# Four mixture-of-experts layers: unit order at the layer ends, work ahead of the gates, and the form of the recurrence

## The edit

1. Each layer's units get an explicit order: at both ends two units of the first half of the tokens, then two of the second; in between as before. Adds to x, sigmoid, y, router and (layers 0 and 2) routing go by halves, in two banks for the logits.
2. Layer 1 does gate and up products of units 0 to 3 ahead of its gates, and keeps their four products in a tile of its own; layer 2 takes the shared expert's two chunks (four units) first, whose gate is one.
3. `y_lo` no longer shares the bytes of `yT`, so its subtraction no longer waits for the router.
4. The recurrence: a forward scan, times (1 - d)(1 + d) on ScalarE without the last position, then a backward scan over that, which yields both directions in one; the present token's weight is added by GpSimd (two additions and one product a segment in place of six operations) or by TensorE in layer 0. The time-reversed copies of the keys are dropped. In layers 1 to 3 the backward scans of a segment and its quotient stand in the same pair of units.
5. Exponents of layers 1 to 3 move from VectorE to GpSimd. The two-way softmax becomes two sigmoids. Loops over units are written out.

```diff
+def unit_order(n):
+    inner = [(j, h) for j in range(2, n - 2) for h in range(2)]
+    return [(0, 0), (1, 0), (0, 1), (1, 1)] + inner + [(n - 2, 0), (n - 1, 0), (n - 2, 1), (n - 1, 1)]
...
+AHEAD1 = 4
+SHARED2 = 4
+FIRST2 = [E, E + 1] + list(range(E))
-SUMS = 6
-NOWS = 2
+SUMS = 3
+NOWS = 1
...
-            for l in range(1, LAYERS):
-                exponent(l)
-                decays(l)
-            route_top2(0, 1)
+            for l in range(1, LAYERS):
+                decays(l)
+            route_top2(0, 0, 2)
+            route_top2(0, 1, 4)
...
-                for n, (out, src) in enumerate(((nf[:, par, :], ekv), (nb[:, par, ::-1], ekvr),
-                                                (df[:, par, :], ek), (db[:, par, ::-1], ekr))):
-                    v.tensor_tensor_scan(out, dec, seg(src, s), 0.0, ALU.mult, ALU.add).then_inc(scan_step, 1)
+            def forward(l, s, par):
+                for side, src in enumerate((ekv, ek)):
+                    v.tensor_tensor_scan(fwd[:, par, side, :], dec, seg(src, s), 0.0,
+                                         ALU.mult, ALU.add).then_inc(fwd_step, 1)
+            def backward(l, s, par, between=None):
+                dve.wait_ge(scaled, g + 1)
+                for side in range(2):
+                    v.tensor_tensor_scan(both[:, par, side, ::-1], dec, fwd[:, par, side, ::-1], 0.0,
+                                         ALU.mult, ALU.add).then_inc(back_step, 1)
...
+            def scale(l, s, par):    # ScalarE
+                act.wait_ge(fwd_step, 2 * (SEGS * l + s) + 2)
+                fn(fwd[:, par, :, 0:T - 1], fwd[:, par, :, 0:T - 1], ACT.Copy,
+                   scale=gain[:, l, bass.ds(s, 1)]).then_inc(scaled, 1)
...
             def sums(l, s, par):    # GpSimd
-                ...
-                tt(df[:, par, :], df[:, par, :], now_d[:, :], ALU.add).then_inc(sum_step, 1)
+                tt(now_n[:, :], seg(euk[:, l], s), seg(kv, s), ALU.mult).then_inc(sum_step, 1)
+                own_wait(back_step, 2 * g + 1)
+                pool.wait_ge(sum_step, n + 1)
+                tt(both[:, par, 0, :], both[:, par, 0, :], now_n[:, :], ALU.add).then_inc(sum_step, 1)
+                own_wait(back_step, 2 * g + 2)
+                tt(both[:, par, 1, :], both[:, par, 1, :], seg(euk[:, l], s), ALU.add).then_inc(sum_step, 1)
...
-            scans(1, 0, 0)
-            over_pairs(dve, E, weigh_input, last_peeled=True)
+            forward(1, 0, 0)
+            for q, (e, h) in enumerate(f0.order):
+                ...
+                if q == 2 * f0.n - 1:
+                    x_add(f0, 0)
+                if q % 2:
+                    quotient(1, s, s % 2)
+                else:
+                    if s + 1 < SEGS:
+                        forward(1, s + 1, (s + 1) % 2)
+                    backward(1, s, s % 2)
+            y_mult(1, 0)
+            x_add(f0, 1)
...
+            router(1, routers[:, 1], E, 0, logit_bank[0])    # TensorE
+            gate1(0)
+            router(1, routers[:, 1], E, 1, logit_bank[1])
+            up1(0)
+            gate1(1)
+            up1(1)
             ...
-            gated(f1, 1, True, lambda j: j + E, lambda: turn_gates(1))
+            for q in range(2, AHEAD1):
+                gate1(q)
+                up1(q)
+            turn_gates(1, 0)
+            turn_gates(1, 1)
+            pe.wait_ge(gT_ready, 4)
+            spread1(0)
+            gate1(AHEAD1)
+            up1(AHEAD1)
+            for q in range(1, AHEAD1 + 1):
+                spread1(q)
+                down1(q - 1)
...
+            router(2, routers[:, 2], E, 0, logit_bank[0])
+            gate2(0)
+            router(2, routers[:, 2], E, 1, logit_bank[1])
+            for q in range(1, SHARED2):
+                gate2(q)
+                down2(q - 1)
+            turn_gates(2, 0)
+            turn_gates(2, 1)
```

More of the change, by code:

```diff
@@ L212, in __init__ @@
                 self.n = chunks
+                self.order = unit_order(chunks)
+                self.at = {unit: q for q, unit in enumerate(self.order)}
                 self.w_in = [sem(f"{name}_w_in{n}") for n in range(3 if name == "f2" else 2)]
@@ L318, in _ @@
                              zrow[:, :].unsqueeze(1).broadcast_to([P, group, XW])).then_inc(xs_zero, 16)
[L320 to L330, removed]
-                else:
[L332 to L337, removed]
+            for j in range(E):
+                if j >= 2:
+                    sp.wait_ge(f0.h_used, f0.free(j - 2))
+                sp.dma_start(wring[:, j % 2, 0:KC * C], t["we"][j * P:(j + 1) * P, :]).then_inc(f0.w_in[j % 2], 16)
+            for j in range(CH1):
+                if j < 2:
+                    sp.wait_ge(f0.h_used, f0.free(E - 2 + j))
+                else:
+                    sp.wait_ge(f1.w_lo, max(split_at[j - 2, "u"], split_at[j - 2, "d"]))
+                sp.dma_start(wring[:, j % 2, :], t["w_l1"][j * P:(j + 1) * P, :]).then_inc(f1.w_in[j % 2], 16)
             sp.wait_ge(f1.w_lo, 2 * f1.n)
@@ L405, in add_bias, with turn_gates @@
-            def add_bias(l, b):
-                pe.wait_ge(bias_split, 1)
[L408 to L420, removed]
+            def turn_gates(l, half):
+                pe.wait_ge(gate_split, gate_part[l, half])
+                for n in range(TT // 2):
+                    last = nc.tensor.transpose(ps_gates[half][:, n * P:(n + 1) * P],
+                                               g3[:, half * TT // 2 + n, :], identb[:, :])
+                last.then_inc(gT_ps, 1)
@@ new lines, in add_bias, with spread @@
+            def add_bias(l, b, h, start):
+                pe.wait_ge(bias_split, 1)
+                pe.wait_ge(gT_ready, 2 * l + h + 1)
+                for c in range(KC):
+                    for part in range(3):
+                        mm(quarter(ps_acc, c, h), biasp[:, b, part, c * P:(c + 1) * P],
+                           gT[:, h * HALF:(h + 1) * HALF], start=start and part == 0, stop=False)
+            def spread(f, q, row, h, lead=0):
+                if q > lead:
+                    pe.wait_ge(f.p_ready, q - lead)
+                mm(ps_w[:, :], sel[:, row, :], gT[:, h * HALF:(h + 1) * HALF], start=True, stop=True).then_inc(f.w_done, 1)
@@ L425, in add_terms @@
                     pe.wait_ge(m_step, QUOT * (g - 1))
[L426 to L432, removed]
+                for side, now in enumerate((seg(eukv, g), seg(euk[:, 0], g))):
+                    pe.wait_ge(back_step, 2 * g + side + 1)
+                    if side == 0:
+                        pe.wait_ge(sum_step, NOWS * g + NOWS)
+                    for n, term in enumerate((both[:, par, side, :], now)):
+                        last = mm(ps_mix(g, par)[:, side * T:(side + 1) * T], ident[:, :], term,
+                                  start=(n == 0), stop=(n == 1))
                 last.then_inc(sum0, 1)
@@ L436, in _ @@
             pe.wait_ge(in_const, 16 * 11)
-            router(0, routers[:, 0], E)
-            turn_gates(0)
+            for h in range(2):
+                router(0, routers[:, 0], E, h, logit_bank[h])
+            turn_gates(0, 0)
             pe.wait_ge(gT_ready, 1)
             spread(f0, 0, 0, 0)
[L443 to L460, removed]
@@ L535, in _ @@
-            router(1, routers[:, 1], E)
+            add_bias(0, 0, 0, True)
+            for q, (e, h) in enumerate(f0.order):
+                if q == 1:
+                    turn_gates(0, 1)
+                    add_bias(0, 0, 1, True)
+                if q + 1 < 2 * f0.n:
+                    spread(f0, q + 1, *f0.order[q + 1])
+                if h == 0:
+                    pe.wait_ge(f0.w_in[e % 2], 16 * (e // 2) + 16)
+                pe.wait_ge(f0.h_ready, q + 1)
+                for c in range(KC):
+                    for k in range(KC):
+                        last = mm(quarter(ps_acc, c, h), wring[:, e % 2, k * C + c * P:k * C + (c + 1) * P],
+                                  hid0[:, q % 2, k, :], start=False, stop=(k == KC - 1 and e == E - 1))
+                last.then_inc(f0.h_used, 1)
@@ new lines, in project @@
+            def project(f, l, ps, off, q):
+                j, h = f.order[q]
+                if h == 0:
+                    pe.wait_ge(f.w_hi, split_at[j, "u"] if f is f1 else j + 1)
+                    pe.wait_ge(f.w_lo, split_at[j, "u"] if f is f1 else j + 1)
+                if j == 0:
+                    pe.wait_ge(y_hi_ready, 4 * l - 2 + 2 * h)
+                for n, (w, y) in enumerate(((w_hi, y_hi), (w_lo, y_hi), (w_hi, y_lo))):
+                    if j == 0 and n == 2:
+                        pe.wait_ge(y_lo_ready, 4 * l - 2 + 2 * h)
+                    for k in range(KC):
+                        last = mm(ps[:, :], w[:, j % 2, off + k * P:off + (k + 1) * P], quarter(y, k, h),
+                                  start=(n == 0 and k == 0), stop=(n == 2 and k == KC - 1))
+                return last
@@ new lines, in gate1, with up1, spread1, down1 @@
+            def gate1(q):
```

(200 more changed lines are left out.)

619 lines of the change are left out of this document (264 added, 355 removed).

## What the kernel has to compute

```python
def _bi_wkv(r, k, v, w, u, time_emb):
    tf = sigmoid(sum(time_emb, axis=-1))[:, None, None]
    decay = exp(-exp(w))[None, :] * (0.5 + 0.5 * tf[:, :, 0])
    ek = exp(minimum(k, 30.0)); ekv = ek * v
    def step(carry, x):
        a, b = carry
        a = a * decay + ekv_t; b = b * decay + ek_t
        ...
    _, (nf, df) = lax.scan(step, init, (ekv_t, ek_t))
    _, (nb, db) = lax.scan(step, init, (ekv_t, ek_t), reverse=True)
    euk = exp(minimum(u + k, 30.0))
    num = nf + nb - ekv + euk * v
    den = df + db - ek + euk
    return sigmoid(r) * (num / maximum(den, 1e-08)) * (0.8 + 0.2 * tf)
# y = _bi_wkv(x, f, f, ...); x = x + ffn(y), four times
# layer 0: top 2 of 8 experts, gate[e] * (y @ We[e] + be[e])
# layer 1: top 2 of 8, dropped beyond a capacity by rank; comb[e] * ((silu(y @ Wg) * (y @ Wu)) @ Wd)
# layer 2: top 2 of 8, gelu experts, plus a shared gelu expert that has no gate
# layer 3: top 4 of 60, silu experts, plus a shared expert behind a sigmoid gate
```

## The kernel as it stood

| | before |
|---|---|
| median of three runs | 700.63 us |
| profiled execution, time | 698.5 us |
| its span in the trace | 696.7 us |
| mean granted TensorE clock | 0.934 |
| PE busy | 582.1 us (84%) |
| VectorE (DVE) busy | 533.1 us (77%) |
| ScalarE (ACT) busy | 264.8 us (38%) |
| GpSimd (POOL) busy | 334.9 us (48%) |

### Profiler output for the unedited kernel

How to read it: one execution, slowest core, us unless ns; L and a number is a source line. 1 busy time by engine, 2 the same in 40 slices (tenths; PEclk the granted TensorE clock), 3 DMA queues, 4 the chain that set the end, 5 groups by cost and what they waited for, 6 DMA issues and landing times. The chain is left out here.

```text
span 696.7 us, 10086 instructions
## 1 busy us (share of the span) xinstructions
PE 582.1 (84%) x2549; PEld 425.9 (61%) x2564; DVE 533.1 (77%) x984; ACT 264.8 (38%) x558; POOL 334.9 (48%) x339
## 2 busy tenths in 40 slices
PE   0675589987988898699989998798999989999980
PEld 0454233355766666455547447798898879878860
DVE  5999899977999997469996711686787767767738
ACT  5200400043232234322234112676676666656620
POOL 3530276513867650368840476275565437433430
PEclk9996699987999999799997999899999999999995
DMA  8990010011011101011112293599999999999634
GB/s 287 341 340 4 0 31 30 31 45 46 24 45 32 36 23 46 0 31 38 39 32 105 76 299 123 170 300 292 297 300 292 282 303 301 281 284 278 173 122 180
DMA packets 63497, 103.80 MB, mean 149 GB/s; under 512 B 10309, under 2 KB 35722, under 8 KB 63320
## 3 DMA queue, kind: packets, MB, share of 16 engines
q1 hardware_dynamic: 45032, 82.24, 38.5%
q10 hardware_dynamic: 12512, 12.44, 6.6%
q0 software_dynamic: 5904, 8.56, 3.8%
HBM read 81.18 MB, written 29.74 MB: 159 GB/s over the span
## 5 line engine op out<-in xcount | busy, mean ns | idle before, releaser
L988 POOL DMA_INDIRECT y_out<-scanbuf,arena x91 | 118.1, 1298 | 119.3 <-ACT scanbuf L846 90.8
L1349 DVE TENSOR_TENSOR w_lo<-arena,w_hi 128x704 fp32r<-128x704 f32 x91 | 81.5, 895 | 55.7 <-ACT w_hi L817 55.4
L1063 DVE TENSOR_TENSOR_SCAN scanbuf<-decay,arena 128x256 f32<-128x256 f32 (+1 forms) x128 | 109.1, 907 | 0.0
L817 ACT CAST w_hi<-arena 128x704 fp32r<-128x704 f32 x91 | 71.1, 782 | 27.2 <-DMA arena<-in_w 24.4
L625 PE MATMUL ps_acc<-w_hi,xg_hi 128*128 128x352 f32 x182 | 67.4, 370 | 11.0 <-DVE w_lo L1349 9.1
L625 PE MATMUL ps_acc<-w_lo,xg_hi 128*128 128x352 f32 x182 | 59.8, 328 | 0.0
L625 PE MATMUL ps_acc<-w_hi,xg_lo 128*128 128x352 f32 x182 | 59.6, 327 | 0.0
L457 PE MATMUL ps_acc<-work,wring 128*128 128x512 f32 x128 | 57.6, 594 | 0.6 <-issue 0.6
L1078 DVE RECIPROCAL scanbuf<-scanbuf 128x256 f32<-128x256 f32 x32 | 55.8, 1745 | 0.6
L643 PE MATMUL ps_w<-arena,hT 88*128 88x256 f32 x184 | 48.2, 384 | 0.6 <-issue 0.6
L643 PE MATMUL ps_m<-arena,hT 88*128 88x256 f32 x180 | 46.3, 379 | 0.6 <-issue 0.6
(11 more groups left out here) (208 smaller groups left out, 1356.7 us busy)
## 6 DMA issues: line engine op xcount, KB each, us to landing
arena<-in_w SPq DMA_DIRECT2D x91, 352.0 KB
arena<-in_w SPq DMA_DIRECT2D x91, 160.0 KB
xs<-zrow SPq DMA_DIRECT2D x4, 3036.0 KB, 23.3
arena<-xs ACTq DMA_DIRECT2D x46, 264.0 KB, 7.1
wring<-in_w_l SPq DMA_DIRECT2D x11, 384.0 KB, 3.2
arena<-y_out SPq DMA_DIRECT2D x8, 512.0 KB, 6.5
wring<-in_w_l SPq DMA_DIRECT2D x10, 256.0 KB, 2.7
arena<-in_w_sh SPq DMA_DIRECT2D x1, 2304.0 KB, 8.7
```

What stands on the lines that cost most here:

```text
L817: nc.scalar.copy(w13_hi[:, r % 2, :], w13[r]).then_inc(wt_hi, 1)
L988: nc.gpsimd.indirect_dma_start(y_out, bass.IndirectOffsetOnAxis(ap=xg[:, j % XRING, C:C + 1].bitcast(I32), axis=0), o3[:, j % ORING, :], N ...
L1063: v.tensor_tensor_scan(out, dec, seg(src, s), 0.0, ALU.mult, ALU.add).then_inc(scan_step, 1)
L1349: v.tensor_tensor(w13_lo[:, r % 2, :], w13[r], w13_hi[:, r % 2, :].bitcast(F32), ALU.subtract).then_inc(wt_lo, 1)
```

## Measured

| | before | after |
|---|---|---|
| median | 700.61 us (696.76 to 701.63, 4 runs) | 689.74 us (687.16 to 692.54, 4 runs) |
| profiled execution, time | 698.5 us | 691.82 us |
| its span | 696.7 us | 690.0 us |
| mean granted TensorE clock | 0.934 | 0.935 |
| TensorE, VectorE busy | 582.1, 533.1 us | 582.2, 514.6 us |

What follows compares the result with a forecast made beforehand. Up to layer 3 TensorE bounds the kernel while fed, VectorE at each layer's entry. Two thirds of 27.9 us open idle (18.6), plus 6.0 for exponents, less about 3 for routing: 21.6 off 700.6, 679 us, between 667 and 693.

Steps and rivals of the forecast that it cites:

- main term: TensorE's waits ahead of routers, turned gates, layer 1's one-hots and down products: two thirds of 27.9 us open, 18.6 us gained.
- VectorE still sets the pace in the middle of layers 1 and 2: Middle of layers 1 and 2: the reason given for taking only two thirds of the open 27.9 us.
- Six exponents off VectorE: Ahead of layer 0's gates: six exponents of 0.993 us each leave VectorE, giving 6.0 us.
- Halving GpSimd's additions: Recurrence: the change halves GpSimd's additions; the forecast's sum holds no time for it.
- The rival: Layers 1 to 3: quotient waits for GpSimd's additions, 1.5 us in 24 pairs, 36 us back, 715 us; slower by over 1%: 0.06.
- Routing by halves: Routing chain: its short operations are issued twice, which takes back about 3 us by estimate.
- Layer 3 only starts earlier: Layer 3: it only starts earlier, its weight stream untouched; no size of its own.

## Afterwards

### Why half of the forecast gain came, and what held the other half

The forecast was 679 us, 21.6 below 700.6; the kernel takes 689.7, a gain of 10.9. The direction was right, and TensorE does work where it used to wait. The step that failed is the size of the main term. The forecast counted TensorE's waits ahead of the routers, the turned gates, layer 1's one-hots and its down products, 35.2 us, left out 7.3 us ahead of the very first router, and took "two thirds, 18.6 us" of the other 27.9. Of these 27.9 us 12.6 went (the four fell from 35.2 to 19.4, but 3.2 of that ahead of the very first router), and new waits stood up behind the work put ahead: all of TensorE's waits between 60 and 385 us fell from 49.1 to 38.9 us, by 10.2. That is what all terms of the sum brought together, against the 21.6 forecast.

That as much as half of the gain came is in part luck. In the profiled executions, which lie 6.7 us apart, layer 0's units 1 to 15 took 55.3 us in place of 60.8: 5.5 us for which the forecast had no term. The entries of layers 0 and 1 did not get shorter: from layer 0's router to its second unit it takes 26.5 us where it took 23.8 (24.0 with the reciprocal left out of later layers' quotients, where unit 0 ran at a granted clock of 1.00), and from layer 1's router to the gate product of unit 5 39.6 where it took 37.1. Of the three entries only layer 2's paid, where four units of the shared expert were pulled ahead: from its router to layer 3's it takes 84.3 us in place of 89.2.

**The main cause.** The work put ahead and the halves of the routing entered the same in-order queues as the chain that makes the gates and the recurrence, and in three places a step stands behind something that it doesn't need. With these three steps alone moved forward in their queues, and not one operation fewer, the kernel took 684.0 us against 689.7.

Layer 0 shows it best. TensorE, ScalarE and VectorE of the changed kernel, start, duration, operation, count, [idle before, releaser]:

```profile
77.05 5.92 PE L476 MATMUL ps_acc<-work,wring 128*128 128x512 f32 x8
...
82.81 0.39 PE L423 MATMUL ps_m<-identb,g 128*128 128x128 bf16 x4
...
83.23 0.59 ACT L766 COPY gT<-ps_m 128x512 bf16<-128x512 bf16 x1 [10.91 <-PE ps_m L423]
83.72 1.33 ACT L749 ACTIVATE scanbuf<-scanbuf,gain 128x510 f32<-128x510 f32 x2
...
84.54 1.27 DVE L1171 TENSOR_TENSOR_SCAN scanbuf<-decay,scanbuf 128x256 f32<-128x256 f32 x2 [6.76 <-ACT scanbuf L749]
...
85.73 1.20 DVE L1320 TENSOR_TENSOR work<-yT,ps_w 128x1024 f32<-128x1024 f32 x1
...
86.98 0.39 PE L440 MATMUL ps_w<-gT,sel 128*128 128x512 bf16 x1 [1.57 <-DVE work L1320]
...
87.21 3.60 PE L476 MATMUL ps_acc<-work,wring 128*128 128x512 f32 x8
```

Read it from the bottom. Unit 1 waits for VectorE's multiplication (L1320); that stands behind a backward scan; the scan waits 6.76 us for its scaled input from ScalarE; ScalarE's scaling stands behind a copy of the second half's gates, which waits 10.91 us for TensorE to turn them; and TensorE turns them only after unit 0, whose products took 5.92 us at the lower clock, where the later ones take 3.60 (granted clock 0.59 over 77.0 to 82.8 us, 1.00 over 87.3 to 90.8). No step of the scaling needs those gates. A lead of 6.6 us at unit 0 is 0.1 at unit 1. Of the 6.5 us lost, 2.3 are unit 0 at the lower clock, 2.4 the second half's turn and biases, which the kernel before did ahead of unit 0, and 1.7 the wait for the scaling. With the scaling ahead of the copy the 1.57 us of TensorE's wait were gone, and unit 1 started at 85.00 in place of 87.21 (0.7 of that is a faster unit 0).

Layer 2 has the same. VectorE, ScalarE and TensorE of the changed kernel:

```profile
283.01 0.69 ACT L814 ACTIVATE work<-ps_g,b 128x512 f32<-128x512 f32 x1 [2.49 <-PE ps_g L492]
283.71 1.28 ACT L760 ACT_TABLE_LOAD   x1
...
285.01 0.20 ACT L760 ACTIVATE small<-small 128x4 f32<-128x4 f32 x1
...
285.41 0.30 DVE L1261 TENSOR_TENSOR r<-oh,small 128x32 f32<-128x32 bf16 x2 [4.84 <-ACT small L761]
...
287.59 0.20 ACT L760 ACTIVATE small<-small 128x4 f32<-128x4 f32 x1 [2.28 <-DVE small L1270]
...
287.91 1.28 ACT L814 ACT_TABLE_LOAD   x1
...
289.20 0.69 ACT L814 ACTIVATE work<-ps_g,b 128x512 f32<-128x512 f32 x1
...
289.94 1.22 PE L492 MATMUL ps_g<-y_hi,w_hi 128*128 128x512 f32 x2 [2.16 <-ACT work L814]
```

The sigmoid of the first half's gates (L760, at 285.01) stands in ScalarE's queue behind two Gelus of the shared expert (L814), each of which waits for TensorE's products, and VectorE waits 4.84 us for it. So the second half's chain comes late too; its sigmoid (287.59) and a table load of 1.28 us stand ahead of the third unit's Gelu, and TensorE waits 2.16 us for that Gelu. The Trainium skill, "ScalarE: Activation LUTs", section "What ACT_TABLE_LOAD costs", gives about 1,283 ns for the load, which the trace bears out, and about 1,380 ns of drain with it, which does not show behind this load: the sigmoid starts 0.02 us after it. The gates are turned 5.0 us later than before, since TensorE now does the four units first. With the sigmoid ahead of the two Gelus and the sigmoid and product of layer 2's input ahead of layer 1's last unit, these 2.16 us were gone, as were 2.8 us of waits around layer 2's router (0.95 and 1.88), and the gates were turned at 289.41 in place of 294.72; 3.6 of these 5.3 us stood already at layer 1's unit 5.

In layer 1 a fourth step stands the same way, and no run moved it. ScalarE and VectorE of the changed kernel:

```profile
152.12 0.57 DVE L1286 TENSOR_TENSOR ex<-mx 128x8 f32<-128x8 f32 x1
...
156.90 0.60 ACT L797 ACTIVATE work<-ps_g 128x512 f32<-128x512 f32 x1 [6.22 <-PE ps_g L492]
157.52 1.28 ACT L754 ACT_TABLE_LOAD   x1
158.81 0.27 ACT L754 ACTIVATE ex<-ex 128x80 f32<-128x80 f32 x1
...
159.12 0.22 DVE L1292 TENSOR_REDUCE sum_e<-ex 128x8 f32<-128x64 f32 x1
```

The exponential of the routing (L754) has its input at 152.7 us and stands in ScalarE's queue behind the Silu of unit 1 (L797), which waits 6.22 us for TensorE. From VectorE's first look at the second half's logits to the end of the exponential it takes 7.5 us (151.58 to 159.08), where it took 2.9 before (154.70 to 157.56); these 4.6 us are most of the 5.4 us of lead that go between layer 1's router and its gates. What moving it would bring is open, as TensorE waits only 0.60 us for the gates there.

In layer 1 the three further units put ahead of the gates are 8.4 us of products, but TensorE must catch up on their down products afterwards, and those come at VectorE's pace, with waits of 1.5 and 1.7 us. TensorE of the changed kernel, the catching up:

```profile
173.73 0.70 PE L521 MATMUL ps_acc<-hid,w_hi 128*128 128x512 f32 x2 [1.54 <-DVE hid L1351]
...
180.59 0.73 PE L521 MATMUL ps_acc<-hid,w_hi 128*128 128x512 f32 x2 [1.68 <-DVE hid L1351]
```

A lead of 0.3 us at the gates is 3.1 at unit 5, so the three units bring 2.8 us there. With two units ahead in place of four the stretch up to unit 5 was 1.8 us longer, not the 5.6 us of products moved behind the gates.

The other points of the forecast:

- *"VectorE still sets the pace in the middle of layers 1 and 2."* It held for layer 1, and that stretch kept its length: two units take 10.7 us before and after, and with the reciprocal left out of layers 2's and 3's quotients the kernel took 678.1 us, the pair 9.4. In layer 2 two units take 7.0 us after and 7.1 before; without the reciprocal 6.7, with ScalarE then waited for as well.
- *Six exponents off VectorE, 6.0 us.* Too large, and counted twice: they shorten the 7.33 us that TensorE waited for layer 0's gates, and two thirds of that wait were in the main term already. In the kernel before the exponents began at 67.80 us, TensorE was on the router until 70.53, and VectorE took up its logits at 72.56 (lines below), so they held the routing up by 2.0 us and not by 6. The gates are turned 6.8 us earlier, but 2.8 of that stood already at the router; the wait for them fell by 4.0, to 3.36.
- *Halving GpSimd's additions was given no price.* With the old sums of layers 1 to 3 in the new order the kernel took 694.8 us, so the new form, the scaling on ScalarE included, is worth 5 us of the 10.9. Layer 0 gained something that the forecast had not seen at all: from unit 1 to the end its units take 3.68 us each in place of 4.05, over 15 units 5.5 us, and VectorE's busy time over these units fell with it, from 58.7 to 53.4 us. But that is not due to fewer operations on GpSimd: with the old sums layer 0's units stayed at 3.68. It goes with the scans no longer running beside GpSimd (below).
- *The rival: the quotient waits for GpSimd in every pair, 36 us.* It did not come about. Among VectorE's waits there is none of a quotient for GpSimd's additions.
- *Routing by halves, 3 us back.* No run separates it. On layer 0's trace VectorE takes 6.7 us from the first logits to the gates of both halves, where one pass took 5.2; the first half's are ready after 3.4.
- *Layer 3 only starts earlier.* Right: 7.3 us ahead at its first routed expert, 6.7 at the end.

VectorE of the kernel before, the last two exponents and the first step of layer 0's routing:

```profile
70.98 1.41 DVE L1028 TENSOR_SCALAR arena<-arena,wu 128x1024 f32<-128x1024 f32 x2
...
72.56 0.21 DVE L1142 COPY lg<-ps_m 128x64 f32<-128x64 f32 x1
```

Some 5 us stay open: with the three steps moved the kernel takes 684.0 against the 679 that were forecast. The exponential behind the Silu in layer 1, the catching up there and the lower clock at the entries are candidates; none was tried by itself.

### What to carry to other kernels

When work is pulled ahead to fill a wait, look at every engine's queue for steps of the chain that ends the wait, and put them ahead of the filler; a step that only waits for another engine's later work (here a copy of the second half's gates) holds up all behind it. Filler whose results VectorE must still take costs VectorE's pace afterwards, and is worth a part of its length (here 2.8 us of 8.4). And count a gain ahead of a wait only up to the next thing that waits, point by point along the chain, not as one share of all idle time.

### What the runs showed of the hardware

Scans on VectorE get longer while GpSimd works. VectorE of the kernel before, layer 0; the first four scans have GpSimd idle, the later ones not:

```profile
77.71 2.43 DVE L1063 TENSOR_TENSOR_SCAN scanbuf<-decay,arena 128x256 f32<-128x256 f32 x4
...
91.35 3.97 DVE L1063 TENSOR_TENSOR_SCAN scanbuf<-decay,arena 128x256 f32<-128x256 f32 x4
...
98.61 0.83 DVE L1080 SCALAR_TENSOR_TENSOR arena<-scanbuf,tfout 128x256 f32<-128x256 f32 x1
...
116.90 2.91 DVE L1063 TENSOR_TENSOR_SCAN scanbuf<-decay,arena 128x256 f32 x4
```

In the changed kernel GpSimd waits for the scans and starts after them, so the scans and its operations don't meet in layer 0:

```profile
90.70 1.27 DVE L1160 TENSOR_TENSOR_SCAN scanbuf<-decay,arena 128x256 f32<-128x256 f32 x2
91.88 1.25 DVE L1171 TENSOR_TENSOR_SCAN scanbuf<-decay,scanbuf 128x256 f32<-128x256 f32 x2
...
92.76 0.89 POOL L1006 TENSOR_TENSOR scanbuf<-scanbuf,now_n 128x256 f32<-128x256 f32 x1 [4.70 <-DVE scanbuf L1171]
...
96.49 0.48 DVE L1191 SCALAR_TENSOR_TENSOR arena<-scanbuf,tfout 128x256 f32<-128x256 f32 x1
```

Four scans take 2.43 to 2.52 us alone and 2.91 (in most segments) to 3.97 us beside GpSimd, a quotient's last step 0.48 and 0.83. With six operations a segment again in the new order, placed behind the scans as well, the scans of layer 0 stayed at 1.26 + 1.24 us, so it is the meeting in time and not the number of operations. The Trainium skill, "SBUF — State Buffer", section "Who interferes with whom", says that a VectorE instruction with two SBUF inputs contends with a GpSimd instruction that reads SBUF; the scan has two inputs, and the trace agrees in kind.

TensorE's granted clock falls at the entries: 0.74 over 140 to 166 us before, 0.80 after with fewer waits in it. The lower level is 0.50 (over 62 to 67 us, on the router), the higher 1.00 (over 282 to 285 us). A pair of layer 2's products takes 1.05 us at the lower and 0.62 at the higher, so a part of what is put into a wait runs slowly: until 281 us in layer 2's entry, and again from 290 to 295 us, behind the wait of 2.16 us. How long it lasts differs: over the 24 to 25 us of layer 2's entry the granted clock was 0.86 in the changed kernel's profile and 0.68 to 0.74 in those of the four other kernels in the new order, so single starts there carry some microseconds of it.
